# Band redistribution inside SBUF, with one adjacency buffer

## The edit

The DRAM scratch is gone. For each chunk, four DMAs copy one band each from the combined tile to its place in `bands`, SBUF to SBUF: three issued by SyncE and one by ScalarE (two and two in the last tile of a layer). `combine` writes over the exponentials, which now have two buffers; the adjacency has one, which ScalarE reloads for tile n + 1 when tile n is combined. ScalarE's `softmax` waits for the copies of tile n - 2 in place of the combination of tile n - 1.

```diff
-        mix = sb("mix", [P, SLOTS, N])
+        probs = sb("probs", [P, SLOTS, N])
-        probs = sb("probs", [P, N])
+        adj_sb = sb("adj_sb", [P, N])
-        scratch = nc.dram_tensor("band_scratch", (SLOTS, CHUNKS, P, BANK), F32).ap()
+        def by_sp(n):
+            return 2 if n % TILES == TILES - 1 else 3
+        def copy_band(queue, n, i, b):
+            queue.dma_start(band(bands, i)[:, n % SLOTS, b], band(probs, b)[:, n % SLOTS, i * BANK:(i + 1) * BANK])\
+                .then_inc(banded[n % SLOTS], DMA)
+        def load_adj(queue, n):
+            for i in range(BANDS):
+                queue.dma_start(band(adj_sb, i), adj_rows[n % TILES, i]).then_inc(adj_loaded, DMA)
...
             def spread(n):                                     # SyncE
                 if n >= SLOTS:
                     sp.wait_ge(tile_turned, (n - SLOTS + 1) * GROUP)
                 for i in range(CHUNKS):
                     sp.wait_ge(combined, n * CHUNKS + i + 1)
-                    sp.dma_start(scratch[n % SLOTS, i], mix[:, n % SLOTS, i * BANK:(i + 1) * BANK])\
-                        .then_inc(bounced[i], DMA)
-                for i in range(CHUNKS):
-                    sp.wait_ge(bounced[i], DMA * (n + 1))
-                    sp.dma_start(band(bands, i)[:, n % SLOTS], scratch[n % SLOTS, i].rearrange("(b c) n -> c b n", b=BANDS))\
-                        .then_inc(banded[n % SLOTS], DMA)
+                    for b in range(by_sp(n)):
+                        copy_band(sp, n, i, b)
...
             def softmax(n):                                    # ScalarE
                 act.wait_ge(biased, n + 1)
-                if n:
-                    act.wait_ge(combined, n * CHUNKS)
+                if n >= SLOTS:
+                    act.wait_ge(banded[n % SLOTS], DMA * BANDS * BANDS * (n // SLOTS))
...
+            def spread(n):                                     # ScalarE
+                if n >= SLOTS:
+                    act.wait_ge(tile_turned, (n - SLOTS + 1) * GROUP)
+                for i in range(CHUNKS):
+                    act.wait_ge(combined, n * CHUNKS + i + 1)
+                    for b in range(by_sp(n), BANDS):
+                        copy_band(act, n, i, b)
+                load_adj(act, n + 1)
             def quarter(layer, t):
-                act.wait_ge(combined, (layer * TILES + min(t, TILES - 1)) * CHUNKS)
                 for k in range(QUARTER):
                     keep_hi(layer * GROUPS * BLOCKS + (t - LAG) * QUARTER + k)
+            def last_spread(n, jj):
+                act.wait_ge(tile_turned, (n - SLOTS + 1) * GROUP)
+                keep_hi(jj)
+                for i in range(CHUNKS):
+                    if i:
+                        keep_hi(jj + i)
+                    act.wait_ge(combined, n * CHUNKS + i + 1)
+                    for b in range(by_sp(n), BANDS):
+                        copy_band(act, n, i, b)
...
             for t in range(LAG + 3, TILES - 1):
                 if t % GROUP == GROUP - 1:
                     keep_q(t // GROUP + 1, first_pair)
                 quarter(0, t)
                 softmax(t)
+                spread(t)
             quarter(0, TILES - 1)
             split_x1(0)
             softmax(TILES - 1)
-            quarter(0, TILES)
+            j0 = BLOCKS * (GROUPS - 1)
+            last_spread(TILES - 1, j0 - QUARTER)
...
             def combine(n):                                    # VectorE
                 dve.wait_ge(inverted, n + 1)
-                dve.wait_ge(adj_loaded[n % SLOTS], BANDS * DMA * (n // SLOTS + 1))
+                dve.wait_ge(adj_loaded, BANDS * DMA * (n + 1))
                 for c in range(CHUNKS):
                     at = slice(c * BANK, (c + 1) * BANK)
-                    nc.vector.scalar_tensor_tensor(mix[:, n % SLOTS, at], probs[:, at], inv_sum[:, n % 2:n % 2 + 1],
-                                                   mix[:, n % SLOTS, at], ALU.mult, ALU.add).then_inc(combined, 1)
+                    nc.vector.scalar_tensor_tensor(probs[:, n % SLOTS, at], probs[:, n % SLOTS, at],
+                                                   inv_sum[:, n % 2:n % 2 + 1], adj_sb[:, at],
+                                                   ALU.mult, ALU.add).then_inc(combined, 1)
```

More of the change, by code:

```diff
@@ L109, in two_layer_attention @@
         bv_hi, bv_lo = (q_hl[0:2, 1, 0, c].rearrange("p (l n) -> p l n", l=LAYERS) for c in range(CC))
-        last_y = mix[:, 0, 0:GROUP * D].rearrange("p (k c) -> p k c", k=GROUP)
-        scratch = nc.dram_tensor("band_scratch", (SLOTS, CHUNKS, P, BANK), F32).ap()
-        probs_by_tile = probs.rearrange("p (i t c) -> p t i c", i=BANDS, c=BAND)
+        last_y = adj_sb[:, 0:GROUP * D].rearrange("p (k c) -> p k c", k=GROUP)
+        probs_by_tile = probs.rearrange("p s (i t c) -> p s t i c", i=BANDS, c=BAND)
         psum = ctx.enter_context(nc.psum_tensor("psum", [P, 8, BANK], F32))
@@ L150, in two_layer_attention @@
         x_loaded = [sem(f"x_loaded{i}") for i in range(CHUNKS)]
-        adj_loaded = [sem(f"adj_loaded{i}") for i in range(SLOTS)]
-        bounced = [sem(f"bounced{i}") for i in range(CHUNKS)]
+        adj_loaded = sem("adj_loaded")
         banded = [sem(f"banded{i}") for i in range(SLOTS)]
@@ L200, in load_wv @@
                     .then_inc(wv_loaded[layer], DMA)
[L202 to L205, removed]
             def spread(n):
@@ L244, in _ @@
             load_wv(0)
-            load_adj(0)
+            load_adj(sp, 0)
             load_qk(1, 0)
@@ L248, in _ @@
             load_wv(1)
-            load_adj(1)
             for n in range(ALL):
                 spread(n)
-                if n + SLOTS < ALL:
-                    load_adj(n + SLOTS)
+                if n == TILES - 1:
+                    load_adj(sp, n + 1)
                 if n == TILES:
@@ L261, in _ @@
                     replace_rows(1)
-                    for pair in range(2):
-                        load_rows(GROUPS - 1, pair)
+            for pair in range(2):
+                load_rows(GROUPS - 1, pair)
             for pair in range(2):
@@ L409, in softmax @@
                 act.wait_ge(biased, n + 1)
-                if n:
-                    act.wait_ge(combined, n * CHUNKS)
-                nc.scalar.activation(probs_by_tile, scores, ACT.Exp, bias=exp_bias[:, n % 2:n % 2 + 1], scale=1.0,
+                if n >= SLOTS:
+                    act.wait_ge(banded[n % SLOTS], DMA * BANDS * BANDS * (n // SLOTS))
+                nc.scalar.activation(probs_by_tile[:, n % SLOTS], scores, ACT.Exp, bias=exp_bias[:, n % 2:n % 2 + 1], scale=1.0,
                                      accum_out=row_sum[:, n % 2:n % 2 + 1]).then_inc(exped, 1)
+            def spread(n):
[6 more added lines that the diff above has]
+                load_adj(act, n + 1)
             def quarter(layer, t):
-                act.wait_ge(combined, (layer * TILES + min(t, TILES - 1)) * CHUNKS)
                 for k in range(QUARTER):
                     keep_hi(layer * GROUPS * BLOCKS + (t - LAG) * QUARTER + k)
+            def last_spread(n, jj):
[7 more added lines that the diff above has]
+                        copy_band(act, n, i, b)
             act.dma_start(ident[:], ident_in).then_inc(ident_loaded, DMA)
@@ L443, in _ @@
             keep_r(1, first_pair)
+            spread(0)
             keep_v(0, 1, second_pair)
@@ L447, in _ @@
             keep_r(2, first_pair)
+            spread(1)
             keep_v(0, 2, second_pair)
@@ L450, in _ @@
             keep_q(1, first_pair)
+            spread(2)
             turn_to_nat(1)
@@ L454, in _ @@
             keep_row_const(1)
+            spread(3)
             softmax(4)
             keep_r(3, first_pair)
+            spread(4)
             keep_v(0, 3, second_pair)
@@ L460, in _ @@
             softmax(LAG)
+            spread(LAG)
             keep_v(0, 5, first_pair)
@@ L464, in _ @@
             keep_v(0, 6, first_pair)
+            spread(LAG + 1)
             keep_q(2, first_pair)
@@ L468, in _ @@
             keep_v(0, 7, first_pair)
+            spread(LAG + 2)
             for t in range(LAG + 3, TILES - 1):
@@ L476, in _ @@
             softmax(TILES - 1)
-            quarter(0, TILES)
+            j0 = BLOCKS * (GROUPS - 1)
+            last_spread(TILES - 1, j0 - QUARTER)
             split_x1(1)
             keep_q(GROUPS, first_pair)
-            j0 = BLOCKS * (GROUPS - 1)
             keep_hi(j0)
@@ L490, in _ @@
             keep_v(1, 2, first_pair)
+            spread(TILES)
             keep_v(1, 3, second_pair)
@@ L493, in _ @@
             keep_v(1, 4, first_pair)
+            spread(TILES + 1)
             keep_v(1, 5, second_pair)
@@ L496, in _ @@
             keep_q(GROUPS + 1, first_pair)
+            spread(TILES + 2)
             softmax(TILES + 3)
             keep_v(1, 6, second_pair)
+            spread(TILES + 3)
             softmax(TILES + 4)
             keep_v(1, 7, first_pair)
-            for t in range(LAG, TILES):
```

(20 more changed lines are left out.)

## The program it belongs to

```python
def _layer(x, cooccur, wq, bq, wk, bk, wv, bv, scale):
    q = x @ wq.T + bq
    k = x @ wk.T + bk
    v = x @ wv.T + bv
    att = jax.nn.softmax(jnp.einsum('ac,bc->ab', q, k) * scale, axis=-1)
    att = att + cooccur
    return jax.nn.relu(att @ v)
h = _layer(x, adj, wq0, bq0, wk0, bk0, wv0, bv0, 1/16) + (x @ wres.T + bres)
h = _layer(h, adj, wq1, bq1, wk1, bk1, wv1, bv1, 1/16) + h
out = layernorm(x + h)
```

## Where the time went without the edit

| what | value |
|---|---|
| median time of 3 runs | 507.37 us |
| time of the profiled execution | 505.56 us, span 503.8 us |
| busy: PE, DVE, ACT, POOL | 458.9, 349.9, 180.2, 158.8 us |
| DMA moved | 109.27 MB, mean 217 GB/s |
| DMA share and rate at 175 to 225 us | 1.01, 263 GB/s |
| PE busy and granted clock at 175 to 225 us | 49.48 of 50 us, 1.00 |
| PE busy and granted clock at 225 to 260 us | 28.82 of 35 us, 0.90 |
| PE busy and granted clock at 460 to 504 us | 28.55 of 44 us, 0.81 |
| one adjacency load, 256 KB, to landing | 6.8 us, median |

### One profiled run, no edit

How to read it: one execution, slowest core, us unless ns; L and a number is a source line. 1 busy time by engine, 2 the same in 40 slices (tenths; PEclk the granted TensorE clock), 3 DMA queues, 4 the chain that set the end, 5 groups by cost and what they waited for, 6 DMA issues and landing times.

```text
span 503.8 us, 5890 instructions
## 1 busy us (share of the span) xinstructions
PE 458.9 (91%) x2028; PEld 372.8 (74%) x2028; DVE 349.9 (69%) x630; ACT 180.2 (36%) x278; POOL 158.8 (32%) x139
## 2 busy tenths in 40 slices
PE   6899989989999999986999989799989998797891
PEld 6788877878888888855887777688778887575681
DVE  3557887756688677786337796567788867687644
ACT  5443325335244333534413422334333433241430
POOL 2000002504343545455400000344435443455451
PEclk8899989999999999997999988899999999978797
DMA  8909999999999999995005999999999997999312
GB/s 276 210 33 269 272 249 261 253 253 244 225 268 266 261 266 246 265 269 110 0 1 157 245 262 259 262 256 261 254 268 261 259 257 210 266 264 246 105 28 56
DMA packets 51774, 109.27 MB, mean 217 GB/s; under 512 B 7836, under 2 KB 13856, under 8 KB 47648
## 3 DMA queue, kind: packets, MB, share of 16 engines
q1 hardware_dynamic: 50528, 108.29, 82.7%
q10 hardware_dynamic: 1152, 0.60, 0.5%
q0 software_dynamic: 64, 0.00, 0.0%
HBM read 73.21 MB, written 35.65 MB: 216 GB/s over the span
## 4 chain that ended last, share of the span: by engine, by line
PE 50%; DMA 23%; DVE 17%; issue 4%; SPq 3%; ACT 1%; POOLq 0%; DVEq 0%; POOL 0%
PE psum L906 20%; PE psum L926 19%; DMA band_scratch<-mix 13%; DMA bands<-band_scratch 7%; DVE mix L612 5%; PE psum L886 5%; DVE turned L632 4%; DVE chunk_max L590 3%; PE psum L859 2%; PE psum L876 2%; DMA turned<-x_columns 2%; PE psum L890 2%; DMA out<-y 1%; SPq L204 1%; ACT probs L412 1%
## 5 line engine op out<-in xcount | busy, mean ns | idle before, releaser
L287 POOL TENSOR_TENSOR ring<-turned,ring 128x512 fp32r<-128x512 f32 x112 | 146.2, 1333 | 315.0 <-ACT ring L406 315.0
L926 PE MATMUL psum<-ring,v_hl 128*128 128x512 f32 x768 | 186.2, 400 | 13.0 <-ACT ring L406 12.8
L906 PE MATMUL psum<-x_hl,q_hl 128*128 128x512 f32 x768 | 187.5, 401 | 9.8 <-ACT probs L412 9.8
L926 PEld LDWEIGHTS psum<-ring,v_hl 128*128 128x128 f32 x768 | 147.3, 194 | 47.5 <-issue 13.9
L906 PEld LDWEIGHTS psum<-x_hl,q_hl 128*128 128x128 f32 x768 | 148.1, 194 | 42.5 <-issue 11.4
L412 ACT ACTIVATE probs<-psum,exp_bias 128x2048 f32<-128x2048 f32 x32 | 63.1, 1970 | 140.6 <-DVE exp_bias L600 140.6
L406 ACT ACTIVATE ring<-turned 128x512 fp32r<-128x512 f32 x128 | 72.5, 623 | 101.1 <-DVE mix L612 42.1
L632 DVE STREAM_TRANSPOSE turned<-bands 128x512 f32<-128x512 f32 x128 | 79.6, 679 | 31.9 <-DMA bands<-band_scratch 31.8
L612 DVE SCALAR_TENSOR_TENSOR mix<-probs,inv_sum,mix 128x512 f32<-128x512 f32 x128 | 93.9, 796 | 2.0 <-DMA mix<-adj 0.9
L590 DVE TENSOR_REDUCE chunk_max<-psum 128x1 f32<-128x512 f32 x128 | 81.7, 678 | 16.0 <-PE psum L906 15.9
L605 DVE RECIPROCAL inv_sum<-row_sum 128x1 f32<-128x1 f32 x32 | 5.0, 155 | 44.0 <-ACT probs L412 44.0
(11 more groups left out here) (66 smaller groups left out, 162.8 us busy)
## 6 DMA issues: line engine op xcount, KB each, us to landing
mix<-adj SPq DMA_DIRECT2D x128, 256.0 KB, 6.8
band_scratch<-mix SPq DMA_DIRECT2D x128, 256.0 KB, 7.1
bands<-band_scratch SPq DMA_DIRECT2D x128, 256.0 KB, 4.2
turned<-x_columns SPq DMA_DIRECT2D x4, 512.0 KB, 7.5
y<-x_rows SPq DMA_DIRECT2D x24, 64.0 KB, 2.0
out<-y SPq DMA_DIRECT2D x24, 64.0 KB, 3.6
mix<-x_rows SPq DMA_DIRECT2D x8, 64.0 KB, 1.9
turned<-wq0T SPq DMA_DIRECT2D x1, 256.0 KB, 3.1
```

The lines of the kernel that those rows point to most:

```text
L287: pool.tensor_tensor(ring_block(jj, 1), turned_block(jj), ring_block(jj, 0).bitcast(F32), ALU.subtract).then_inc(pool_lo, 1)
L906: ins = nc.tensor.matmul(psum[:, c, :], q_hl[:, gg % 2, a, jc, t * P:(t + 1) * P], x_hl[:, b, jc, c * BANK:(c + 1) * BANK], start=(i == 0 ...
L926: ins = nc.tensor.matmul(z_ps[:, cc, :], v_hl[:, a, j, cc * P:(cc + 1) * P], ring[:, jj % RING, b], start=(j == 0 and b == 0 and a == 0), ...
```

## Forecast, written ahead of the run

The prediction took TensorE as the limit in the middle of a layer, with the DMA engines full too; 11 us at layer ends, 1 us an end for matmuls and 3 us for traffic made 16 us, giving 492 us, range 480 to 510.

## On the chip

New time over old: 1.0334, so slower.

The changed kernel takes 524.28 us (median of 4 runs, 522.73 to 525.41) against 507.12 us for the kernel before on the same chip: 1.0334 times the time, with a 95% interval of 1.0301 to 1.0367. It is 17 us slower. The profiled execution has a span of 522.2 us, 18.4 us more than before.

A forecast was written before the change was run, and what follows sets the result against it.

The forecast's parts named there:

- nearly balanced: Middle of a layer: a loop of 11.4 us against a tile of 10.9 us plus queries or values; no cost charged.
- the loop of combination, issue, landing and combination: Adjacency reload each tile: combination 2.74 us, four ScalarE issues 1.82, landing 6.8, then the next combination; 11.4 us.
- strongest way to the other side: Single adjacency buffer makes each of 32 tiles about 0.8 us late, 25 us in all, near 516 us; slower 0.24.
- ScalarE has room: ScalarE in each tile: eight issues cost it about 3.6 us, with nothing charged in the likeliest case.
- 16 us without the costs: Whole kernel: 11 us from layer ends, 1 us an end from faster matmuls, 3 us from lighter DMA traffic.
- 6.5 us were expected at each layer end: Each layer end: 5.5 us less TensorE standing, plus 1 us from 72 matmuls running nearer 0.227 us.
- almost all in the two layer ends: TensorE's 12.8 us of standing for split blocks was placed almost wholly at the two layer ends.
- 5.5 us: Each layer end: taken off TensorE's stop for split blocks, 11 us over both ends.
- as estimated (3.5): Layer end: last copies issued about 1 us behind the last combination, some 2.5 us to land, 3.5 us remain.
- lighter DMA traffic: A third less DMA traffic shortens VectorE's 31.8 us of band waits and TensorE's 9.8 us for exponentials: 3 us.

## Afterwards

### Why the prediction was wrong

- **The main cause.** The reload of the only adjacency buffer left too late, and ScalarE's own work stood behind the issuing. The change put two kinds of work behind each combination on ScalarE's queue, which works in order: its band copies with the reload, and then its own copies of v and high parts. The loads left 3.6 us after the combination began, and the next combination followed 12.0 to 12.3 us after the last; and whatever ScalarE did next was late by the eight issues. With the same one buffer and the same wait, but the loads issued by SyncE at the end of the combination (2.8 us after it began) and ScalarE's copies of v ahead of its band copies, the kernel took 495.67 us, 0.9706 of the kernel before, where the changed kernel is at 1.0334. Taking the loads off ScalarE is not enough: with the same order on ScalarE, but SyncE's loads behind six of its band copies, they left 4.6 us after the combination began, and the kernel took 517.05 us, 1.014 of the kernel before.
- **The step that failed: "nearly balanced", charged nothing.** The prediction set the loop of combination, issue, landing and combination at 11.4 us. It began the issue at the end of the combination, 2.74 us in, and took 1.82 us for four loads, as SyncE issues them. On ScalarE they began 3.6 us in, behind the last band copy; the last of the four began 1.7 us after the first and landed 6.6 to 6.9 us after that (6.8 predicted, also counted from the start of an issue, so that the prediction counted the last issue twice). That is 12.0 to 12.3 us. Against the mean tile of the middle of layer 0, 12.2 us in the kernel before, even this looks balanced; but tiles differ, and combinations that had followed each other after 10.3 to 11.5 us now did so after 12.1 to 12.3. The prediction had the loop as its strongest way to the other side, 0.8 us in each tile and 516 us in all, and gave slower a chance of only 0.24. No working stands behind the 0.8 (11.4 less 10.9 is 0.5), and without the wait for the load the kernel was 12 us faster, not 25.
- **The second failed step: "ScalarE has room".** The room was read from busy time, 180.2 of 503.8 us. The eight issues took about 4.8 us a tile (eight of about 0.6), not 3.6, and above all they stand in the order ahead of other work. At the start of layer 0 ScalarE took up at 42.5 us a part of v whose matmuls had ended at 37.7 us, and the tile took 13.3 us, not 10.2. In the middle of the layer, in two kernels that don't wait for the load, high parts started 7.0 us after the combination began with eight issues on ScalarE and 3.7 us with four, and the four fewer gave 12 us of 501. The issues also wait in the order: in a tile of the kernel with eight, beside a combination of 3.77 us, ScalarE's four band copies, under 0.6 us each, stretched over 3.48 us. The Trainium skill, in "DMA: Bandwidth & Descriptors", section "Anatomy of one DMA — SWDGE (gpsimd) path", says that the wait for a semaphore happens on the sequencer that issues the DMA; the trace agrees, for ScalarE's high part came only after the 3.48 us and the loads behind them.
- **The two costs hide each other.** Without the wait for the load alone (every tile combined with the first tile's adjacency) the kernel took 513.93 us, with ScalarE's copies of v put ahead of its band copies alone 521.54, with both 501.23, and with the loads on SyncE as well 488.94. An edit that removes one of two chains of nearly equal length shows only the distance to the other.
- **What one buffer costs.** With loads sent by SyncE at the end of the combination and waited for, 495.67 us; with loads that nobody waits for, 488.94. By the ratios to the kernel before (0.9706 and 0.9602) that is about 5 us. Some of it is order and not wait, since in the second kernel the band copies go ahead of the loads, and its loads land in DRAM. A kernel with two adjacency buffers and the SBUF copies was not tried.
- **The gain was there, though its terms were off.** The prediction expected 16 us without the costs. The kernel at 488.94 us, with costs taken away and the SBUF copies kept, gains 20 us; that the sums are close is in part luck. 6.5 us were expected at each layer end; that kernel's stretches give 5.4 and 1.8, the changed kernel's 3.9 and 1.8. One reason lay in the trace of the kernel before: of the 12.8 us that TensorE stood for split blocks, read as "almost all in the two layer ends", 6.6 lay at the end of layer 0, 3.2 at the end of layer 1 and 2.9 inside layer 1, so that this wait had no 5.5 us to give at the second end. The other is VectorE's order. In the changed kernel the last bands landed 3.4 us after the combination at the end of layer 0, as estimated (3.5), and 4.8 us after it at the end of layer 1; but the transposes began after 5.5 and 6.0 us (before 9.7 and 7.0), with no wait for bands, right behind a sum that stands ahead of them in VectorE's program (timeline of the changed kernel):

```profile
246.12 1.28 DVE L686 SCALAR_TENSOR_TENSOR x1T<-psum,x1T 128x512 f32<-128x512 f32 x2
...
247.32 2.48 DVE L669 STREAM_TRANSPOSE turned<-bands 128x512 f32<-128x512 f32 x4
...
483.69 1.29 DVE L686 SCALAR_TENSOR_TENSOR x1T<-psum,x1T 128x512 f32<-128x512 f32 x2 [2.41 <-PE psum L963]
484.90 2.48 DVE L669 STREAM_TRANSPOSE turned<-bands 128x512 f32<-128x512 f32 x4
```

For lighter DMA traffic 3 us were expected; between its layer ends the kernel at 488.94 us gains 0.1 us in layer 0 and 10.8 in layer 1. How much of this is the copies and how much the second buffer of exponentials was not tried.

### What to carry to other kernels

A DMA issued by an engine that also computes costs that engine's order, not only its time: look at what stands behind the wait and the issues in its program, since a profile shows neither as busy. With one buffer that is reloaded each round, add up the loop from the start of the use to the start of the next with the issue times of the queue that will issue, compare it with the shortest round and not with the mean, and put the reload ahead of every DMA that can wait (at the end of layer 0, where the copies could not, that order cost 4 us). Where an edit takes a cost away and little changes, look for a second chain of the same length before dropping the theory.

### What the runs showed of the hardware

- A load of 256 KB took 0.59 us to issue on ScalarE's queue and 0.42 to 0.46 on SyncE's (medians; of the changed kernel and of the two kernels in which all loads are SyncE's and are waited for); with loads that landed in DRAM it was 0.59 to 0.61 us on either queue. A band copy of 64 KB took about 0.6 on both. A band copy landed 3.8 us after its issue by SyncE and 2.0 us by ScalarE in the changed kernel; with the loads on SyncE behind the copies, landing in DRAM, it was 2.1 us by SyncE (medians).
- The combination slows when GpSimd subtracts beside it. At the end of layer 0 in the changed kernel (timeline):

```profile
231.19 7.78 POOL L287 TENSOR_TENSOR ring<-turned,ring 128x512 fp32r<-128x512 f32 x5 [6.87 <-ACT ring L406]
...
236.70 5.17 DVE L648 SCALAR_TENSOR_TENSOR probs<-probs,inv_sum,adj_sb 128x512 f32<-128x512 f32 x4 [0.92 <-DMA adj_sb<-adj]
```

Four chunks took 5.17 us there and 2.74 us where GpSimd rested. In two kernels without the wait for the load a chunk took 849 ns on the mean with eight issues on ScalarE and 780 with four. In one tile of the first GpSimd was still subtracting for 1.9 us of the combination, which took 3.77 us; in the same tile of the second it had ended 2.1 us before, and the combination took 2.74 us. Late high parts make late low parts, and these meet the next combination; how much of the time this costs no run takes apart from the rest. The Trainium skill, in "SBUF — State Buffer", section "Who interferes with whom", says that a VectorE instruction with two inputs in SBUF shares a read port with GpSimd; the 5.17 us agree.
